# A megakernel with attention and a final linear layer: output and final weights loaded and split in their own places, without stage buffers

### What does this kernel compute?

```python
mod = (silu(c) @ wmod).reshape(c.shape[0], 6, 1, -1)
sa, ca, ga, sb, cb, gb = (mod[:, i] for i in range(6))
ga = (2 * (ga >= 0) - 1) * maximum(abs(ga), 0.25)
gb = (2 * (gb >= 0) - 1) * maximum(abs(gb), 0.25)
h = layernorm(x) * (1 + ca) + sa
# causal attention with rotary embedding on Q and K, 4 query heads to a key head
x = x + ga * (attention(h, Wq, Wk, Wv) @ Wo)
h = layernorm(x) * (1 + cb) + sb
# out = h @ W.T + b, plus a low-rank update: the rank (8, 16, 32 or 64) of each token is
# the top-1 of softmax(h @ gate_w.T + gate_b), the update h @ A[:r].T @ B[:, :r].T
x = x + gb * ffn(h, W, b, A, B, gate_w, gate_b)
```

### What does the change do?

The eight pieces of `wo` and the eight of `w` each land in the half of their own home that later holds the low part, which is subtracted in place; every piece has a semaphore of its own, and there are no stage buffers. Pieces 4, 5, 6, 0 and 1 of `wo` are loaded before the last group, the others at its start; VectorE splits all eight at steps 2 + 4k and 3 + 4k of the last group (before: six of them, at steps 8 + 5k and 9 + 5k, with the copies of the last two on ScalarE behind the group). The values are laid out by key group, so that groups that are done make room for `wo7` and for two tiles of `x_own`, which now lands in four tiles with semaphores of their own. `w` is used in its natural order; `w7` lies in the home of `wo5` and waits for the last product with it. The last two pairs of denominators are issued at step 3 behind the group instead of 7, and the fill products at 2, 4 and 5 instead of 2, 3 and 4. The indexing of `xo` by tile in `normalise`, `finish` and the store, and the names in `weight_low_last`, are left out below.

```diff
--- before.py
+++ after.py
@@ -179,18 +179,14 @@
 LAST_HIGH_ROT = 4
 
 TILES = TOWN // P
-F_STAGE = 3
-WO_AT = (24, 32, 48, 72, 184, 136, 96, 104)
-WO_DVE = 6
-
+WO_AT = (24, 32, 48, 72, 184, 136, 56, 0)
 W_AT = [80 + 8 * k for k in range(KB)]
-W_ORDER = [k for k in range(KB) if W_AT[k] not in WO_AT] + [3, 2, 7]
-F_PIECES = [("wo", k) for k in range(KB)] + [("w", k) for k in W_ORDER]
-NFP = len(F_PIECES)
+XO_AT = (8, 12, 64, 68)
 POOL_W = KB - 3
 
 WO_EARLY = [(k, (0, 1)) for k in range(5)]
-WO_STEP = [(HKV - 1) * NS + 12 + 5 * i for i in range(WO_DVE)]
+WO_STEP = [(HKV - 1) * NS + 12 + 5 * i for i in range(len(WO_EARLY))]
+WO_SPLIT = [(HKV - 1) * NS + 2 + 4 * k for k in range(KB)]
 NARROW = WO_STEP[0] - 2
 
 
@@ -207,8 +203,9 @@
 LAST_WIDE = max(n for n in range(NARROW) if exp_buf(n) == 2)
 
 WO_FILL = [(k, (2,)) for k in range(3)]
-FILL_STEP = ALL_STEPS + PV_LAG
-assert FILL_STEP + len(WO_FILL) <= END
+FILL_STEP = [ALL_STEPS + s for s in (2, 4, 5)]
+LAST_DEN = ALL_STEPS + 3
+assert FILL_STEP[-1] < END
 
 WO_LATE = [(5, (0, 1)), (6, (0, 1)), (7, (0,)), (7, (1,))] + [(k, (2,)) for k in range(3, KB)]
 WO_LATE += [(k, (3,)) for k in (4, 7, 6, 5, 3, 2, 0, 1)]
@@ -269,7 +266,7 @@
             return nc.alloc_sbuf_tensor_at(name, shape, dt, offset=arena_base + int(kib * KIB))
 
 
-        v = at(0, "v", [P, NT, KV])
+        v = at(0, "v", [P, HKV, NT, D])
         hT = [at(144, "hT0", [P, 2, KB, CH], F32R),
               at(16, "hT1", [P, 2, KB, CH], F32R)]
 
@@ -305,17 +302,18 @@
         rden = at(182, "rden", [P, CH])
 
 
-        xo = v[:, :, :].rearrange("p (n a) c -> p n (a c)", a=C // KV)
+        xo = [at(a, f"xo{n}", [P, C]) for n, a in enumerate(XO_AT)]
         gates = at(16, "gates", [P, 2, C])
         wo = [at(a, f"wo{k}", [P, 2, C], F32R) for k, a in enumerate(WO_AT)]
         hT_g = at(40, "hT_g", [P, 2, 2, KB, P], F32R)
-        stage_g = [at(a, f"stage_g{i}", [P, C]) for i, a in enumerate((56, 60, 195))]
+        wo_full = [at(a + 4, f"wo_full{k}", [P, C]) for k, a in enumerate(WO_AT)]
         hf_g = at(72, "hf_g", [P, C])
         bb = at(76, "bb", [RMAX + 1, C])
         w = [at(a, f"w{k}", [P, 2, C], F32R) for k, a in enumerate(W_AT)]
+        w_full = [at(a + 4, f"w_full{k}", [P, C]) for k, a in enumerate(W_AT)]
         xh = at(176, "xh", [P, TILES, C])
         extra = at(192, "extra", [P, KB, XW])
-        w_extra = at(64, "w_extra", [P, 2, KB, XW], F32R)
+        w_extra = at(194.25, "w_extra", [P, 2, KB, XW], F32R)
 
         mod = small("mod", [P, NMOD])
         ident = small("ident", [P, P])
...
@@ -495,14 +494,6 @@
         def pair_blocks(i):
 
             return (i, KB + i) if i < LEAD else (2 * i, 2 * i + 1)
-
-        def split_g(i):
-
-            if i == NFP:
-                return extra[:, :, :], w_extra[:, 0, :, :], w_extra[:, 1, :, :]
-            name, k = F_PIECES[i]
-            dst = (wo if name == "wo" else w)[k]
-            return stage_g[i % F_STAGE][:, :], dst[:, 0, :], dst[:, 1, :]
 
         with nc.Block() as block:
             @block.sync
@@ -643,8 +634,23 @@
                 for m in range(3, QB - 2):
                     store(OWN, m)
 
+                def load_wo(k):
+                    sp.dma_start(wo_full[k][:, :], rows(io["wo"])[:, k, :]).then_inc(wo_in[k], 16)
+
+                def load_w(k):
+                    sp.dma_start(w_full[k][:, :], rows(io["wT"])[:, k, :]).then_inc(w_in[k], 16)
+
+                def load_xo(n):
+                    sp.dma_start(xo[n][:, :], io["x_own"][n * P:(n + 1) * P, :]).then_inc(xo_in[n], 16)
+
                 for g in range(HKV):
                     shift_rows(g)
+                    if g == HKV - 2:
+                        for k in (4, 5, 6):
+                            load_wo(k)
+                        sp.wait_ge(scores_ready, (HKV - 2) * NS)
+                        for k in (0, 1):
+                            load_wo(k)
                     if g == 0:
                         for m in range(QB - 2, QB):
                             store(OWN, m)
@@ -661,37 +667,37 @@
                         load_q(g + NST - 1)
                         load_k(g + NST - 1)
 
-                def load_piece_g(i):
-                    name, k = F_PIECES[i]
-                    if i >= F_STAGE:
-
-                        before = i - F_STAGE
-                        if before < KB:
-                            sp.wait_ge(wo_lo, before + 1)
-                        else:
-                            sp.wait_ge(w_lo, before - KB + 1)
-                    src = rows(io["wo" if name == "wo" else "wT"])[:, k, :]
-                    sp.dma_start(stage_g[i % F_STAGE][:, :], src).then_inc(fstage_in[i % F_STAGE], 16)
-
-
                 sp.wait_ge(max_scores, LAST_USE[HKV - 1] + 1)
-                for i in range(F_STAGE):
-                    load_piece_g(i)
+                sp.wait_ge(scores_ready, (HKV - 1) * NS)
+                for k in (2, 3):
+                    load_wo(k)
+                sp.wait_ge(pv_done, (HKV - 1) * NT)
+                load_wo(7)
+                load_xo(0)
                 sp.dma_start(extra[:, :, 0:RMAX], rows(io["aT"])).then_inc(consts_in, 16)
                 sp.dma_start(extra[:, :, RMAX:XW], rows(io["gate_wT"])).then_inc(consts_in, 16)
                 sp.dma_start(gate_b[:, :], io["gate_b"].rearrange("(a n) -> a n", a=1).broadcast_to((P, NR))).then_inc(consts_in, 16)
-                for i in range(F_STAGE, KB):
-                    load_piece_g(i)
-
+
+                sp.wait_ge(den_done, HKV * PAIRS - 2)
+                sp.wait_ge(pv_done, HKV * NT - 4)
+                for k in (0, 1):
+                    load_w(k)
                 sp.wait_ge(scores_ready, ALL_STEPS)
                 sp.wait_ge(gates_out, 16 * 2)
                 for j in range(2):
                     sp.dma_start(gates[:, j, :], GATES[j:j + 1, :].broadcast_to((P, C))).then_inc(gates_in, 16)
-
+                for k in (2, 3):
+                    load_w(k)
                 sp.wait_ge(pv_done, HKV * NT)
-                sp.dma_start(xo, io["x_own"].rearrange("(a p) c -> p a c", p=P)).then_inc(xo_in, 16)
-                for i in range(KB, NFP):
-                    load_piece_g(i)
+                load_xo(1)
+                sp.wait_ge(den_done, HKV * PAIRS)
+                load_w(4)
+                load_w(5)
+                load_w(6)
+                load_xo(2)
+                load_xo(3)
+                sp.wait_ge(wo_used, wo_count(5))
+                load_w(7)
 
                 sp.wait_ge(wo_used, wo_count(3))
                 sp.dma_start(bb[0:RMAX, :], io["bT"]).then_inc(consts_in, 16)
...
@@ -822,12 +828,13 @@
                             output_low(g - 1)
 
 
-                for i in [*range(KB, KB + POOL_W), NFP]:
-                    src, hi, lo = split_g(i)
-                    pool.wait_ge(fhi_done, i - WO_DVE + 1)
-                    nc.gpsimd.tensor_tensor(lo, src, f32(hi), ALU.subtract).then_inc(w_lo, 1)
-                    if i - KB in ROOT_AFTER:
-                        froot(ROOT_AFTER[i - KB])
+                for k in range(POOL_W):
+                    pool.wait_ge(fhi_done, k + 1)
+                    nc.gpsimd.tensor_tensor(w[k][:, 1, :], w_full[k][:, :], f32(w[k][:, 0, :]), ALU.subtract).then_inc(w_lo, 1)
+                    if k in ROOT_AFTER:
+                        froot(ROOT_AFTER[k])
+                pool.wait_ge(fhi_done, KB + 1)
+                nc.gpsimd.tensor_tensor(w_extra[:, 1, :, :], extra[:, :, :], f32(w_extra[:, 0, :, :]), ALU.subtract).then_inc(w_lo, 1)
                 for n in range(2, TILES):
                     froot(n)
 
@@ -889,8 +896,8 @@
                     if k == KB - 1:
                         for b in range(2):
                             act.wait_ge(acc_done, unit_no(ch, KVB + 2 * b + 1) + 1)
-                            nc.scalar.activation(v[:, ch * TT + 2 * b:ch * TT + 2 * b + 2, :].rearrange("p a c -> p (a c)"),
-                                                 acc[:, KVB + b, :], ACT.Copy).then_inc(v_free, 1)
+                            nc.scalar.activation(v[:, :, ch * TT + 2 * b:ch * TT + 2 * b + 2, :].rearrange("p g a d -> p a g d"),
+                                                 acc[:, KVB + b, :].rearrange("p (a g d) -> p a g d", g=HKV, d=D), ACT.Copy).then_inc(v_free, 1)
                 for k in OWN_LAST:
                     modulate(OWN, k)
                 weight_high(KV_SPLITS + 2)
@@ -918,23 +925,9 @@
                     act.wait_ge(o_done, g + 1)
                     nc.scalar.activation(ot[:, 0, g, :], o[:, :], ACT.Copy).then_inc(o_hi, 1)
 
-                def weight_high_g(i):
-                    src, hi, _ = split_g(i)
-                    if i < NFP:
-                        act.wait_ge(fstage_in[i % F_STAGE], 16 * (i // F_STAGE + 1))
-                    else:
-                        act.wait_ge(consts_in, 16 * (NCONST - 2))
-                    if i < KB:
-
-                        act.wait_ge(den_done, HKV * PAIRS - 2)
```

(96 more changed lines are left out.)

### What did one profiled run look like?

One profiled execution on the slowest core, in us unless ns is written; L12 is line 12 of the kernel. 1 busy time (PEld: TensorE's weight loads), 2 busy tenths in 40 slices (PEclk: granted clock), 3 DMA queues, 4 the chain that ended last, 5 costly groups with the idle time before them and its releaser, 6 DMA issues.

```text
span 655.4 us, 9880 instructions; the slowest of 8 cores (639.7 to 655.4 us)
## 1 busy us (share of the span) xinstructions
PE 573.5 (88%) x3796; PEld 393.2 (60%) x3796; DVE 429.4 (66%) x912; ACT 295.1 (45%) x540; POOL 304.2 (46%) x184
## 2 busy tenths in 40 slices
PE   2759999999709889999999999999997999979997
PEld 2547888888607665555545454545553557758885
DVE  5655968867658896686867777776854804494353
ACT  0326585678101025465645555565645333362200
POOL 1553575557714314647474656647375262720000
PEclk9578999999958898999999899989999899979999
DMA  8999587894979438230404031220004407520010
GB/s 210 310 335 319 186 264 271 277 307 177 298 158 175 73 66 108 33 89 2 97 1 99 1 75 25 44 56 2 1 1 116 160 1 194 200 74 0 34 64 33
DMA packets 57746, 80.84 MB, mean 123 GB/s; under 512 B 41249, under 2 KB 41505, under 8 KB 53090
## 3 DMA queue, kind: packets, MB, share of 16 engines
q1 hardware_dynamic: 57698, 80.20, 44.3%
HBM read 69.56 MB, written 10.49 MB: 122 GB/s over the span
## 4 chain that ended last, share of the span: by engine, by line
PE 63%; DVE 15%; DMA 10%; ACT 4%; POOL 4%; SPq 3%; issue 2%; DVEq 0%; ACTq 0%
PE ps L1481 11%; PE ps L1464 10%; PE ps L1441 10%; PE ps L1619 9%; DMA pair<-in_wmodT 5%; PE ps L1492 5%; PE ps L1393 4%; PE ps L1408 4%; PE ps L1428 3%; DMA stage_g<-in_wT 3%; PE ps L1516 2%; DVE ps L1160 2%; SPq L563 2%; POOL w L828 2%; DVE rden L1193 2%
## 5 line engine op out<-in xcount | busy, mean ns | idle before, releaser
L961 ACT ACTIVATE probs<-ps 128x512 f32<-128x512 f32 (+1 forms) x320 | 154.6, 537 | 143.1 <-PE ps L1464 81.8
L814 POOL TENSOR_TENSOR probs<-probs,probs 128x1920 f32<-128x1920 f32 (+3 forms) x64 | 152.4, 2383 | 128.2 <-PE ps L1481 115.4
L1441 PE MATMUL ps<-kst,qst 96*128 96x512 f32 (+2 forms) x320 | 126.5, 417 | 34.1 <-DMA qst<-q_scratch 19.7
L1157 DVE TENSOR_REDUCE maxp<-ps 128x1 f32<-128x512 f32 x192 | 125.4, 681 | 39.4 <-PE ps L1441 38.0
L1464 PE MATMUL ps<-qst,kst 98*128 98x512 f32 (+1 forms) x320 | 122.4, 402 | 3.8 <-ACT probs L961 3.6
L1441 PEld LDWEIGHTS ps<-kst,qst 96*128 96x128 f32 x320 | 63.1, 199 | 49.7 <-issue 20.1
L1464 PEld LDWEIGHTS ps<-qst,kst 98*128 98x128 f32 x320 | 61.3, 192 | 48.1 <-issue 29.7
L1160 DVE CUSTOM_DVE_ANT_0 ps<-ps,mask_f 128x128 f32<-128x128 f32 (+3 forms) x128 | 62.0, 494 | 25.0 <-PE ps L1441 24.2
L1481 PE MATMUL ps<-probs,v 128*32 128x512 f32 (+15 forms) x1024 | 78.4, 426 | 0.0
L738 POOL TENSOR_TENSOR hT<-h_full,hT 128x512 fp32r<-128x512 f32 x40 | 53.4, 1335 | 48.9 <-ACT h_full L851 48.6
L1041 DVE SCALAR_TENSOR_TENSOR pair<-pair,ps 128x1024 f32<-128x1024 f32 x48 | 56.6, 1216 | 29.7 <-DMA pair<-in_wmodT 29.5
(11 more groups left out here) (124 smaller groups left out, 709.5 us busy)
## 6 DMA issues: line engine op xcount, KB each, us to landing
pair<-in_wmodT SPq DMA_DIRECT2D x24, 1024.0 KB, 10.8
x<-in_x SPq DMA_DIRECT2D x16, 512.0 KB, 11.4
kst<-k_scratch SPq DMA_DIRECT2D x24, 256.0 KB, 7.2
qst<-q_scratch SPq DMA_DIRECT2D x24, 256.0 KB, 5.0
wq_full<-in_wq SPq DMA_DIRECT2D x8, 512.0 KB, 8.3
k_scratch<-qhl SPq DMA_DIRECT2D x8, 512.0 KB, 4.6
q_scratch<-qhl SPq DMA_DIRECT2D x32, 128.0 KB, 4.3
stage_g<-in_wo SPq DMA_DIRECT2D x8, 512.0 KB, 3.9
```

Source lines behind the costliest of these rows:

```text
L814: nc.gpsimd.tensor_tensor(both, both, probs[second % PB][:, 2 * j + 1:NT, :, :], ALU.add).then_inc(pair_added, 1)
L961: nc.scalar.activation(probs[tile % PB][:, u0:u1, :, :].rearrange("p u h r -> p (u h r)"), s_exp[exp_buf(n)][:, 0:(u1 - u0) * P], ACT.Exp, ...
L1157: nc.vector.tensor_reduce(found, rows_in, AX.X, ALU.max).then_inc(max_taken, 1)
L1441: ins = nc.tensor.matmul(s_max[:, r % RING_BUFS, 0:(t1 - t0) * P], qst[i][0:3 * D, u, :], kst[i][0:3 * D, t0 * P:t1 * P], start=True, stop ...
```

### What were the times without the change?

| | before |
|---|---|
| time, median of 3 runs | 653.37 us (651.5 to 659.8) |
| profiled execution, its own time | 657.17 us |
| span of its slowest core (core 2) | 655.4 us |
| spans of all cores | 639.7 to 655.4 us |
| TensorE matmul busy | 573.5 us, 88% |
| TensorE weight load busy | 393.2 us, 60% |
| VectorE busy | 429.4 us, 66% |
| ScalarE busy | 295.1 us, 45% |
| GpSimd busy | 304.2 us, 46% |
| chain that ended last, by engine | PE 63%, DVE 15%, DMA 10%, ACT 4%, POOL 4% |
| granted TensorE clock, 480 to 500 us | 1.00 |
| granted TensorE clock, 500 to 510 us | 0.90 |
| granted TensorE clock, 530 to 580 us | 1.00 |
| granted TensorE clock, 580 to 600 us | 0.83 |
| granted TensorE clock, 600 to 640 us | 1.00 |

### What happened to the run time?

Faster: a run takes 1.0% less time than it did.

Side by side on one chip, the kernel takes 0.9896 of the time of before (95% interval 0.9865 to 0.9928). On the 654.25 us that the kernel before had in those 21 runs that is 6.8 us less (4.7 to 8.8). The changed kernel's plain median of 21 runs is 651.71 us (642.43 to 708.61); it stands closer to that of before than the ratio says, because executions in which the cores of one die ran at a lower clock are in the medians and are left out of the ratio.

What follows compares the result with a forecast made beforehand. The prediction took TensorE, 88% busy, to bound the kernel at the end, with only gaps and slow stretches to win: 4.9 + 3.4 + 1.4 = 9.7 us of 653.4, so 643.7 us, range 637.5 to 650.5.

Steps and rivals of the forecast that it cites:

- the main cause: First early output product: TensorE waits 3.1 us for wo0's low part, then runs at reduced clock; removing both gives 4.9 us.
- three terms: Predicted gains: 4.9 us at the first output product, 3.4 us before the first linear, 1.4 us from tile 0's clock.
- the early landing in a home of its own: First output product: wo0 and wo1 loaded a group earlier, so the low part is ready some 5 us before wanted.
- The second gap: Before the first linear: TensorE waits 2.5 and 1.9 us at tile 0; start moves from 584.3 to near 581, 3.4 us won.
- the early landing of `w` and `x_own`: Before the first linear: seven weights and x_own there early remove the wait for tile 0.
- What would be left: Before the first linear: w7, loaded after wo5's last product, takes about 3.7 us; copies, affine and low part follow.
- The term for the clock at the head of the linear: Tile 0's linear takes 15.15 us against 12.25 for the next; smaller gaps give back about half, 1.4 us.
- The earlier denominators and the layout of the values: End of the kernel: moving the last denominators forward and the values' layout should not move the end.
- The danger that the prediction named: Last group: eight VectorE splits stretch GpSimd's additions, TensorE waits at each denominator, clock falls; 3 us for some, ending about 660.

### Why was the prediction right on the main cause and 2.9 us too high?

The forecast was 9.7 us less by three terms; the kernel became 6.8 us faster (ratio 0.9896, interval 4.7 to 8.8 us), so the sum was too large beyond the noise.

**The main cause is the place of one subtraction in VectorE's order.** The prediction said that TensorE waits 3.1 us at the first product with the output weight, for the low part of its piece, because that subtraction stands behind a reciprocal and beside a long GpSimd addition, and that the matmuls behind the wait run at a lower clock for 1.8 us: 4.9 us. Measured: the wait of 3.1 us stood on seven of eight cores, 2.7 us in the mean, and is gone on all; the stretch from that first product to the last product with the values fell from 38.0 to 36.4 us as the mean of all cores. That is 4.3 us together. The subtraction itself took 4.77 us where it began during an addition of 4.25 us on GpSimd, and takes 1.23 us at its new place ahead of both. It was tested both ways. The changed kernel with the splits put back six steps, its transfers left early, took 1.0001 of the time of before, with the wait of 3.1 us back on seven cores. The kernel before with only the split of this one piece moved one step ahead took 0.9939, 4.0 us less (1.0 to 7.0), and no core waited, though the transfer of the piece was as late as ever. So the early landing in a home of its own, which the prediction named beside the order, is not what closed this gap.

**The second gap was real, but its size and its shares were read from one core.** The prediction had the first linear 3.4 us sooner after the last product with the values, with TensorE waiting 2.5 us for the normalised tile 0 and 1.9 us for its affine. The profiled cores say just that for the size: 39.0 us before, 35.5 after. The mean of eight says 37.8 and 35.4, so 2.3 us: in the kernel before the stretch differs by core, 35.3 to 39.0 us, and the profiled core was one of the longest. This term was 1.1 us too large. The wait for the normalised tile was 2.5 us on the profiled core alone and 0.75 us in the mean; the larger one was that for the affine, which ScalarE does only behind the copy of the last piece of the final weight: 2.4 us in the mean, 1.0 after.

That the early landing of `w` and `x_own` makes this gain was right: with their loads put back behind the attention, with and without the waits that stage buffers bring, the stretch was 37.5 and 38.5 us, and the kernel took 0.9936 and 0.9935 of the time of before (intervals that overlap with that of 0.9896). With those waits TensorE waited mostly for the affine (2.0 us), without them for VectorE: GpSimd makes the root that normalises tile 0 behind four low parts of `w`, VectorE waited 8.46 us for it on one core, against 2.29 us in the changed kernel, and came late with all that follows. So it is the early landing, not the absence of the stage buffers' waits.

**What would be left was right.** The prediction had `w7` tied to the last product with `wo5`, with 3.7 us of transfer and the affine behind it. The transfer takes 3.40 us, ScalarE waits for it ahead of the affine, and all cores of the profiled execution agree within 0.2 us on the length of the stretch, which fits one chain that decides on all. With the affine moved ahead of `w7` the linear began another 2.0 us sooner, but no gain of the whole can be seen (0.9885 against 0.9886, each to about half a per cent): TensorE then waited 1.65 us for VectorE inside the linear, and that took 66.7 us instead of 63.7 and 64.7 us.

**The term for the clock at the head of the linear failed.** The prediction gave 1.4 us to a shorter slow stretch behind smaller gaps. On the profiled cores the first tile went from 15.15 to 14.11 us, but over all cores the linear took 64.1 us before and 63.7 and 64.7 us in two executions after: nothing that can be told from chance. On the profiled core the granted clock still falls behind the transposes, 0.73, 0.50 and 0.91 in the three stretches of 2 us from 572 us on, though the two waits left there are only 1.12 and 1.39 us. Seven of eight cores lose 1.7 or 3.4 us in the linear to a clock at half of full speed, the level of 1.2 GHz; only one loses none.

The three terms as measured, 4.3, 2.3 and about 0, come to 6.6 us and meet the 6.8 of the ratio. The earlier denominators and the layout of the values did nothing that can be seen: behind the last denominators TensorE ran 102 matmuls with `wo` without a gap, as it had been busy for all of 550 to 570 us before, and the first scores began at 235.2 us before and 234.8 after. The danger that the prediction named, more splits on VectorE that stretch GpSimd's additions and make TensorE wait for them in the last group, did not come: the longest addition took 4.29 us after and 4.25 before, and in that group TensorE now waits only for ScalarE, at most 0.6 us at a time, as it also did before.

### What carries over to other kernels?

When an engine waits for a small operation on another, look first at what stands ahead of it in that engine's order and what runs beside it: moving one copy and its subtraction by one step gave 4.0 us, and rebuilding the buffers 6.8. Before a gap is put into a sum, read it on every core of the trace: here the slowest core had 39.0 us where the mean was 37.8, and a wait of 2.5 us that was 0.9 at most on the others. And ask what stands right behind a wait before paying for its removal; here the first linear came 2.0 us sooner, and the next wait, 1.65 us long, and the clock left nothing of it that could be measured.

### What did the runs show of the hardware?

A VectorE subtraction with two inputs in SBUF, 1.22 us alone, took 4.77 us when it began 0.56 us into a GpSimd addition of 4.25 us, in the kernel before and again in the run with the split put back; it ended 1.1 us after the addition. The times fit a wait until the other is through, and then the whole subtraction, better than a sharing at lower speed. By that the trace agrees with the Trainium skill, page "SBUF — State Buffer", section "Who interferes with whom", which has the port pair that VectorE and GpSimd share as an exclusive lock, and a VectorE instruction with two inputs in SBUF as one that contends with a GpSimd instruction that reads SBUF. A copy does the same here: one of 0.68 us took 4.28 us in the changed kernel, begun 0.56 us into an addition of 4.29 us, and ended 0.55 us after it. Reciprocals don't: with the split of `wo0` alone moved ahead, three of them took 2.58 us together, most of it beside the same long addition, against 0.95 us for one ahead of it.

A half clock can follow short waits, and the length of the wait doesn't tell what it costs. In the run with the affine ahead of `w7`, a wait of 1.65 us ahead of the small products of the first tile was followed by a granted clock of 0.59 from 575 to 580 us and 0.86 from 580 to 590 us, and seven of eight cores lost 3.4 us in the linear. But in the second execution of the changed kernel four cores lost 3.4 us at the same place behind a wait of 0.5 us, and in the first execution one core had that wait and lost nothing. Which of the wait and the small products brings the clock down was not tested. The attention stage lost 3.4 to 15.4 us to the clock on single cores of the kernel before; that spread is larger than the whole gain of this change, and its cause was not looked into.
